# Attention A on eight banks: the order of the scores for maxima, the second scores and the values' transposes

## The diff under test

The maxima's steps 4 to 7 take four banks that steps 0 to 3 do not use, and steps 8 to 11 the first four again. The second scores start after all scores for maxima. The values' transposes go to another bank and stand between the two halves of tile 0's query projection; ScalarE copies them right after the keys. The later waits and bank tables follow from this, and chunks 10, 12 and 13 of the weights are cast one place later on ScalarE. The work done is the same. The diff:

```diff
--- before.py
+++ after.py
@@ -254,12 +254,13 @@
         q_bank_a = [t_bank, o_bank]
 
 
-        m_bank_a = [s_bank[0], s_bank[1], y_bank[0], y_bank[1], qk_bank, s_bank[0], s_bank[1], y_bank[0], qk_bank, s_bank[0],
-                    s_bank[1], y_bank[0]]
-        e_bank_a = [v_bank, t_bank, o_bank, y_bank[1], t_bank, y_bank[1], s_bank[0], s_bank[1], y_bank[0], o_bank, t_bank,
+
+        m_bank_a = [s_bank[0], s_bank[1], y_bank[0], y_bank[1], qk_bank, v_bank, t_bank, o_bank, s_bank[0], s_bank[1], y_bank[0],
                     y_bank[1]]
-        max_bank_a = [y_bank[1], y_bank[0]]
-        token_bank_a, head_bank_a, y_bank_a = [o_bank, s_bank[0]], [o_bank, s_bank[1]], [qk_bank, y_bank[0]]
+        e_bank_a = [qk_bank, v_bank, t_bank, o_bank, s_bank[0], s_bank[1], y_bank[0], qk_bank, t_bank, o_bank, s_bank[0],
+                    s_bank[1]]
+        vt_bank_a, max_bank_a = qk_bank, [y_bank[1], y_bank[1]]
+        token_bank_a, head_bank_a, y_bank_a = [y_bank[1], s_bank[0]], [v_bank, s_bank[1]], [qk_bank, y_bank[0]]
         qkp_bank = [qk_bank, v_bank]
 
 
@@ -568,6 +569,11 @@
                 act.wait_ge(kv_done_a, 1)
                 act.activation(k_a, kv_a, ACT.Identity, bias=strip_col(1), scale=strip_col(0))\
                    .then_inc(k_done_a, 1)
+                act.wait_ge(v_proj_a, TT)
+                act.wait_ge(zeroed_a, 2)
+                act.activation(v_a[:, :, :, 0:HSA], vt_bank_a[:, 0:TT * P].rearrange("p (t g n) -> p t g n", t=TT, g=KVA)[:, :, :, HSA:],
+                               ACT.Copy).then_inc(v_done_a, 1)
+                act.activation(v_a[:, :, :, SUM_AT], v_a[:, :, :, SUM_AT], ACT.Copy, bias=1.0).then_inc(v_done_a, 1)
                 for c in ACT_EARLY[0]:
                     split_high(c)
                 for i in range(GH // 2):
@@ -575,11 +581,6 @@
                     act.activation(q_half(1, i), q_psum(1, i), ACT.Copy, scale=strip_col(0)).then_inc(q_act_a, 1)
                 for c in ACT_EARLY[1]:
                     split_high(c)
-                act.wait_ge(v_proj_a, TT)
-                act.wait_ge(zeroed_a, 2)
-                act.activation(v_a[:, :, :, 0:HSA], v_bank[:, 0:TT * P].rearrange("p (t g n) -> p t g n", t=TT, g=KVA)[:, :, :, HSA:],
-                               ACT.Copy).then_inc(v_done_a, 1)
-                act.activation(v_a[:, :, :, SUM_AT], v_a[:, :, :, SUM_AT], ACT.Copy, bias=1.0).then_inc(v_done_a, 1)
                 for c in ACT_EARLY[2]:
                     split_high(c)
                 for m in range(NE):
@@ -1006,6 +1007,11 @@
                             pe.wait_ge(k_done_a, 1)
                         if n == 4:
                             pe.wait_ge(mask_done_a, 4)
+                            pe.wait_ge(v_done_a, 1)
+                        if n in (6, 7):
+                            pe.wait_ge(q_act_a, n - 5)
+                        if n == 11:
+                            pe.wait_ge(shifted_a, 1)
                         last_read = [i for i in range(n) if m_bank_a[i] is m_bank_a[n]]
                         if last_read:
                             pe.wait_ge(masked_a, last_read[-1] + 1)
@@ -1031,8 +1037,6 @@
                 def transpose_max(tile):
 
                     pe.wait_ge(masked_a, LAST_MAX[tile] + 1)
-                    if tile == 0:
-                        pe.wait_ge(early_in, 16)
                     for t in range(GH):
                         ins = pe.transpose(max_bank_a[tile][:, t * P:t * P + P], max_a[:, tile, t, :], ident)
                     ins.then_inc(max_psum_a, 1)
@@ -1041,16 +1045,6 @@
 
                     for m in ms:
                         tile, kt, _ = EXP_STEPS[m]
-                        if m == 0:
-                            pe.wait_ge(v_done_a, 2)
-                        if m in (1, 2):
-                            pe.wait_ge(q_act_a, m)
-                        if m == 3:
-                            pe.wait_ge(shifted_a, 1)
-                        if m == 8:
-                            pe.wait_ge(shifted_a, TT)
-                        if m == 9:
-                            pe.wait_ge(ot_done_a, 1)
                         exps = [i for i in range(m) if e_bank_a[i] is e_bank_a[m]]
                         maxima = [n for n in range(NM) if m_bank_a[n] is e_bank_a[m]]
                         if exps:
@@ -1072,7 +1066,8 @@
                 def weigh_groups(tile, kt, gs):
 
                     if kt == 0 and gs[0] == 0:
-                        pe.wait_ge(*((oh_done_a, tile) if tile else (v_done_a, 2)))
+                        pe.wait_ge(*((ot_done_a, 1) if tile else (v_done_a, 2)))
+                        pe.wait_ge(exp_a, 1 + 1)
                     for g in gs:
                         m = EXP_STEPS.index((tile, kt, g))
                         pe.wait_ge(exp_a, m + 1)
@@ -1084,7 +1079,7 @@
                 def transpose_to_tokens(tile):
 
                     pe.wait_ge(oh_done_a, tile + 1)
-                    pe.wait_ge(exp_a, (2, 6)[tile] + 1)
+                    pe.wait_ge(*((exp_a, 10 + 1) if tile else (shifted_a, TT)))
                     for t in range(GH):
                         ins = pe.transpose(token_bank_a[tile][:, t * P:t * P + P], ot_heads[:, tile, t * P:t * P + P], ident)
                     ins.then_inc(o_psum_a, 1)
@@ -1097,14 +1092,15 @@
 
                 def transpose_heads(tile):
                     pe.wait_ge(o_done_a, tile + 1)
-                    pe.wait_ge(exp_a, (2, 7)[tile] + 1)
+                    if tile:
+                        pe.wait_ge(exp_a, 11 + 1)
                     transpose_tile(o_a[:, tile, :], [head_bank_a[tile][:, k * P:k * P + P] for k in range(KC)], ot_psum_a)
 
                 def project_out_a(tile):
                     pe.wait_ge(ot_done_a, tile + 1)
                     if tile == 0:
                         pe.wait_ge(wo_a_in, 16)
-                    pe.wait_ge(*((exp_a, 8 + 1) if tile else (masked_a, 8 + 1)))
+                    pe.wait_ge(exp_a, (7, 6)[tile] + 1)
                     for k in range(KC):
                         ins = pe.matmul(y_bank_a[tile][:, 0:C], ot_a[:, tile, k, :], wo_a[:, k, :], start=(k == 0),
                                         stop=(k == KC - 1), skip_group_check=True)
@@ -1113,7 +1109,8 @@
                 def transpose_x1(tile):
                     pe.wait_ge(ln_done["a"], LN_COUNT * (tile + 1))
                     if tile == 0:
-                        pe.wait_ge(exp_a, 11 + 1)
+                        pe.wait_ge(exp_a, 8 + 1)
+                        pe.wait_ge(o_done_a, 1)
                     else:
                         pe.wait_ge(ht_lo_done, KC)
                         pe.wait_ge(o_done_a, TT)
@@ -1306,38 +1303,40 @@
                     ins.then_inc(q_proj_a, 1)
 
                 def transpose_v_a(tile):
+                    pe.wait_ge(early_in, 16)
                     pe.wait_ge(kv_done_a, 1)
-                    pe.transpose(v_bank[:, tile * P:(tile + 1) * P], kv_a[:, tokens(tile)], ident).then_inc(v_proj_a, 1)
-
-                for i in range(GH // 2):
-                    pe.wait_ge(q_in[i], 16)
-                    project_q_a(0, i)
+                    pe.transpose(vt_bank_a[:, tile * P:(tile + 1) * P], kv_a[:, tokens(tile)], ident).then_inc(v_proj_a, 1)
+
+                pe.wait_ge(q_in[0], 16)
+                project_q_a(0, 0)
+                transpose_v_a(0)
+                transpose_v_a(1)
+                pe.wait_ge(q_in[1], 16)
+                project_q_a(0, 1)
                 masks_of_maxima(range(0, 4))
                 scores_side_by_side(range(0, 4))
                 project_q_a(1, 0)
                 project_q_a(1, 1)
-                transpose_v_a(0)
-                transpose_v_a(1)
+                masks_of_maxima(range(4, 8))
                 transpose_max(0)
-                masks_of_maxima(range(4, 8))
                 scores_side_by_side(range(4, 8))
+                masks_of_maxima(range(8, 12))
+                scores_side_by_side(range(8, 12))
                 add_masks(range(0, 4))
                 scores_less_max(range(0, 4))
-                masks_of_maxima(range(8, 12))
-                scores_side_by_side(range(8, 12))
-                add_masks((4, 5))
+                add_masks(range(4, 8))
+                transpose_max(1)
                 weigh_groups(0, 0, range(0, 4))
-                add_masks((6, 7))
-                transpose_max(1)
+                scores_less_max(range(4, 8))
+                add_masks((8, 9))
                 transpose_to_tokens(0)
-                scores_less_max(range(4, 8))
+                add_masks((10, 11))
                 transpose_heads(0)
-                add_masks((8, 10, 9, 11))
                 scores_less_max(range(8, 12))
                 project_out_a(0)
                 weigh_groups(1, 0, range(0, 4))
                 weigh_groups(1, 1, range(0, 4))
-                keep_warm(o_bank, T)
+                keep_warm(t_bank, T)
                 transpose_to_tokens(1)
```

(6 more changed lines are left out.)

## What the kernel has to compute

```python
# layer 1, per batch element (T = C = 256, 16 heads of 16, 4 key/value heads)
q = (x @ Wq.T).reshape(b, t, 16, 16)...        # grouped: 4 query heads share one key head
k = (x @ Wk.T).reshape(b, t, 4, 16)...
v = (x @ Wv.T).reshape(b, t, 4, 16)...
att = jnp.einsum('bkgqd,bkjd->bkgqj', q, k) * 0.25
att = jnp.where(mask, att, -jnp.inf)           # causal, window of 128, plus the first 4 keys
att = softmax(att)
y = jnp.einsum('bkgqj,bkjd->bkgqd', att, v)
x = layernorm(x + y @ Wo.T)                    # "attention A" ends here
# layer 2: layernorm, rotary attention with 16 heads of 128 ("attention B"), residual,
# layernorm, mixture of 4 experts (top 2, gelu), residual, and a last layernorm
x = layernorm(x + ffn(x))
```

## The kernel as it stood

| what | value |
|---|---|
| time, median of 3 runs | 154.47 us (140.4 to 155.47) |
| the profiled execution's own time | 141.22 us |
| its span on the slowest core | 139.4 us (137.5 to 139.4 over the cores) |
| PE busy | 130.0 us, 93% |
| DVE busy | 91.7 us, 66% |
| ACT busy | 85.5 us, 61% |
| POOL busy | 79.5 us, 57% |
| share of PE in the chain that ended last | 80% |
| share of DVE in that chain | 11% |

### Profiler output for the unedited kernel

One profiled execution on the slowest core, in us unless ns is written; L12 is line 12 of the kernel. 1 busy time (PEld: TensorE's weight loads), 2 busy tenths in 40 slices (PEclk: granted clock), 3 DMA queues, 4 the chain that ended last, 5 costly groups with the idle time before them and its releaser, 6 DMA issues.

```text
span 139.4 us, 2980 instructions; the slowest of 8 cores (137.5 to 139.4 us)
## 1 busy us (share of the span) xinstructions
PE 130.0 (93%) x939; PEld 104.9 (75%) x939; DVE 91.7 (66%) x347; ACT 85.5 (61%) x255; POOL 79.5 (57%) x104
## 2 busy tenths in 40 slices
PE   5998998997999999999999998999999999999950
PEld 2587554333879989899999987778888888979840
DVE  1057647149665768879878953788976277688783
ACT  4168582796785215456655759866775478886820
POOL 4049986049899995997977885243533134020250
PEclk9999999999999988889999999999999999999999
DMA  3999899924687910000000004993000000000011
GB/s 102 212 281 316 188 263 255 311 63 110 165 189 185 240 51 0 5 0 0 2 5 0 2 0 121 288 296 129 0 5 0 2 5 0 2 0 5 0 36 39
DMA packets 6911, 13.51 MB, mean 97 GB/s; under 512 B 880, under 2 KB 2032, under 8 KB 6640
## 3 DMA queue, kind: packets, MB, share of 16 engines
q1 hardware_dynamic: 6608, 13.06, 33.7%
q10 hardware_dynamic: 288, 0.26, 0.9%
HBM read 13.05 MB, written 0.26 MB: 96 GB/s over the span
## 4 chain that ended last, share of the span: by engine, by line
PE 80%; DVE 11%; ACT 3%; issue 3%; POOL 0%; DVEq 0%; ACTq 0%
PE s_bank L1165 10%; PE t_bank L1176 5%; PE qk_bank L125 4%; DVE qk_ring L663 4%; PE o_bank L1195 3%; PE v_bank L125 3%; PE y_bank L125 3%; PE y_bank L127 3%; PE v_bank L127 3%; PE y_bank L126 3%; PE v_bank L126 3%; PE qk_bank L127 3%; PE qk_bank L126 3%; PE y_bank L1195 3%; PE s_bank L1289 3%
## 5 line engine op out<-in xcount | busy, mean ns | idle before, releaser
L413 POOL TENSOR_TENSOR w_lo<-stage,w_hi 128x512 fp32r<-128x512 f32 x24 | 30.0, 1284 | 14.9 <-ACT w_hi L472 14.9
L543 ACT ACTIVATE pt_b<-t_bank 128x128 f32<-128x128 f32 (+1 forms) x32 | 10.6, 330 | 20.5 <-PE t_bank L1176 20.4
L427 POOL TENSOR_TENSOR arena<-arena,rows_b 128x256 f32<-128x256 f32 x16 | 10.0, 622 | 19.0 <-DVE rows_b L755 19.0
L520 ACT ACTIVATE arena<-arena,rows_b 128x128 f32<-128x128 f32 (+1 forms) x32 | 14.4, 449 | 4.2 <-DVE rows_b L749 4.1
L749 DVE CUSTOM_DVE_ANT_0 arena<-s_bank,consts 128x128 f32<-128x128 f32 (+1 forms) x32 | 11.3, 353 | 8.6 <-issue 4.9
L438 POOL TENSOR_TENSOR rot<-qk_ring 128x384 f32<-128x384 f32 x16 | 16.1, 1008 | 0.0
L738 DVE SCALAR_TENSOR_TENSOR qk_ring<-qk_bank,cols,consts 128x256 f32<-128x256 f32 x32 | 13.2, 475 | 4.0 <-PE qk_bank L127 4.0
L420 POOL TENSOR_TENSOR w_lo<-stage,w_hi 128x256 fp32r<-128x256 f32 x16 | 11.7, 734 | 7.0 <-ACT w_hi L479 7.0
L472 ACT ACTIVATE w_hi<-stage 128x512 fp32r<-128x512 f32 x24 | 14.0, 634 | 1.2 <-DMA stage<-w_b_dram 1.2
L738 DVE SCALAR_TENSOR_TENSOR qk_ring<-v_bank,cols,consts 128x256 f32<-128x256 f32 x32 | 13.2, 474 | 0.0
L1176 PE MATMUL t_bank<-consts,arena 128*128 128x128 f32 x48 | 11.6, 295 | 0.6 <-ACT arena L527 0.5
(11 more groups left out here) (278 smaller groups left out, 387.4 us busy)
## 6 DMA issues: line engine op xcount, KB each, us to landing
stage<-w_b_dram SPq DMA_DIRECT2D x32, 256.0 KB, 5.7
arena<-w_moe_dram SPq DMA_DIRECT2D x2, 1024.0 KB, 9.8
qk_ring<-rows_dram SPq DMA_DIRECT2D x1, 640.0 KB, 4.7
consts<-consts_dram SPq DMA_DIRECT2D x1, 392.0 KB, 6.3
arena<-w_a_dram SPq DMA_DIRECT2D x2, 144.0 KB, 5.3
arena<-xt_dram SPq DMA_DIRECT2D x1, 256.0 KB, 4.1
xs<-x_dram SPq DMA_DIRECT2D x1, 256.0 KB, 6.2
arena<-w_out_a_dram SPq DMA_DIRECT2D x1, 256.0 KB, 6.3
```

The source lines that it names most:

```text
L413: pool.tensor_tensor(w_lo[:, region(c)], stage[c % NSTAGE][:, :], w_hi[:, region(c)].bitcast(F32), ALU.subtract).then_inc(w_lo_done, 1)
L520: act.activation(probs_b[:, i, 0:n], probs_b[:, i, 0:n], ACT.Exp, bias=neg_max_b[:, i:i + 1], scale=-1.0, accum_out=row_sum_b[:, i:i + 1]) ...
```

## Expected

It took TensorE, never idle from 35.83 to 48.00 us, to set the end. Savings of 1.90 and about 0.6 less about 0.2 gave 2.3 us in attention A, 2 to 2.3 off 141.22: 138.7 us, range 137.0 to 140.7.

## Timing with the edit

Faster: a run takes 0.86% less time than it did.

The changed kernel takes 139.25 us (median of 4 runs, 138.96 to 139.38). Against the kernel before, the ratio is 0.9914, 95% interval 0.9887 to 0.994: 0.9% faster, or 1.2 us of about 140.4. The medians of the kernel before, 154.47 of three runs and 147.45 with a fourth, contain executions in which some cores ran at a lower granted clock; the ratio leaves those out and rests on 140.40 and 140.44 us for the kernel before. The forecast was 138.7 us with a range of 137.0 to 140.7, so the time lies in the range, but the forecast gain of 2 to 2.3 us (2.5 between the profiled 141.22 and the forecast 138.7) is about twice the measured one.

The account below looks back on a forecast made before the run.

Parts of the forecast that it names:

- the forecast gain of 2 to 2.3 us: Whole kernel: time expected to come off the profiled 141.22 us.
- 1.90 us wait of VectorE: Attention A: VectorE's idle time before the last four maxima of query tile 1, forecast to vanish whole.
- 1.29 us wait: Attention A: VectorE's idle time before tile 1's first four maxima, of which about 0.6 us was forecast as saved.
- the cost of the values' transposes: Attention A's start: putting these transposes first was to cost about 0.2 us on the way to the first maxima.
- The step that failed: Attention A: tile 0's second scores come about 1.2 us later, but their exponentials overlap the remaining maxima.
- the gain of the maxima, 2.3 us: Attention A: tile 1's second scores near 21.9 instead of 24.24 us, first output projection about 26.1 instead of 28.32.
- hold back a share of it: Behind attention A: GpSimd, busy from 35.83 to 48.00 us, passes on only part, its end 1.7 us earlier.
- The rival of a slower kernel: TensorE's clock falls sooner or again, costing about 2.2 us; with delayed casts about 144 us; slower by over 2%: 0.08.

## Review

### Why the prediction was right in its direction and twice too large

**The main cause.** The new order takes 2.34 us off the maxima of tile 1, but attention A ends only 1.2 us earlier, because the work on tile 0 now comes last. Its second scores are made after all scores for maxima instead of between them, so its first exponential starts 8.87 us after the first reduction instead of 7.40. From there a chain runs through ScalarE's exponentials, the weighing, the copy, the transposes to tokens, VectorE's normalisation and the transposes back, and in TensorE's program order the last second scores of tile 1 stand behind that chain. That this work ends last is shown three times. One normalising multiplication more on tile 0, on a VectorE idle on both sides of it, lengthened the stretch from the first reduction to the first layernorm by 0.46 us, from 17.62 to 18.08. Moving tile 0's transposes to tokens one place earlier shortened it by 0.42 us, to 17.20. Starting tile 1's second scores 0.73 us earlier, at the price of a later weighing of tile 0, made it 0.54 us longer.

Two things are less sure. That the late exponentials are the root is read from the trace, as no run brought them forward; TensorE's program order has a share, for ScalarE's copy of the weighed heads ended at 24.24 us and the transposes that need it stood behind other work until 25.16. And of the 1.13 us that got lost between the addition of tile 1's maxima and the first layernorm, that one move gave back 0.42; no run gave back the other 0.71. It has the size of the later start of tile 1's second scores (0.73 us), but the kernel with both moves together was not run.

**The maxima: nearly right.** The forecast took the whole 1.90 us wait of VectorE and 0.6 of its 1.29 us wait as saved. The first is gone and the second is 0.36 us, 0.93 less, but VectorE's two waits for the transposes of the maxima grew by 0.20 and 0.39 us. In all the second addition starts 2.34 us sooner after the first reduction, where the forecast had 2.5 before the cost of the values' transposes.

**The values' transposes: the cost right, the saving behind it left out.** The forecast charged 0.2 us for putting them in front of the first maxima. They do cost 0.22 us in front of the first reduction (4.28 against 4.06 us from the first query projection). But with them and their copies put back behind the query projections, the masks of tile 1's first maxima wait for the copy, and the stretch from the first reduction to the first layernorm is 0.93 us longer. In this bank layout and order of copies their early place is worth 0.7 us.

**The step that failed.** The forecast said that tile 0's second scores come about 1.2 us later "but their exponentials then overlap the rest of the maxima", and so carried the gain of the maxima, 2.3 us, almost undiminished to the output projection, from 28.32 to about 26.1 us. The delay was seen and nearly right in size (1.47 us at the first exponential), but it was given no consequence. The overlap is real and beside the point: what follows those exponentials has to end before the last second scores. Step by step, the 2.34 us of the addition are 1.61 at the next second scores, since the weighing ahead of them waits for the late exponentials (1.65 us for eight instructions that took 1.06), 1.21 at the last second scores, behind tile 0's normalisation, for which TensorE waited 0.24 us, and its transposes, and 1.21 at the layernorm. Less the 0.22 at the start that is 1.0 us, where the forecast had 2.2 at the output projection.

The Trainium skill, "PSUM — Partial Sum Buffer", section "Engine vs sequencer instructions", says that TensorE's matmuls start and complete in program order while the other engines' queues are strictly first in, first out. The trace agrees: tile 1's maxima were added from 22.06 us on, 0.69 us long, and the scores that need them started only at 23.53, when the weighing listed ahead of them was through.

**The rest of the kernel: the gain is passed on.** The forecast let GpSimd, which makes the weights' low parts, hold back a share of it (its end 1.7 us earlier for 2.3 of gain). The distance from the first layernorm's addition to attention B's first projection is the same 5.98 to 6.00 us. From that addition to the end of the span it was 108.5 and 108.4 us on the two cores before that were granted 1.00 from 48 to 60 us, and 108.4 to 108.9 us, 108.6 on average, on the eight after. The lengthening by 0.46 us and the shortening by 0.42 us agree with the times, of one and of two executions: 139.66 us for the one and 138.57 and 139.04 for the other against 139.25. The whole-kernel gain of 1.2 us and the 1.0 us found in attention A agree within the spread of the runs. With ScalarE's casts put back in their old places GpSimd ended 0.43 us earlier and the time was 0.9937 of before, no better than the changed kernel's 0.9914. So little was held back behind attention A; one or two tenths of a microsecond stay open.

**The base.** The forecast subtracted from the profiled 141.22 us; its own gain of 2 to 2.3 us gives 138.9 to 139.2, and the 138.7 that it named is 0.2 below that. The other executions of that kernel which the comparisons use took 140.1 to 140.5 us. Four of the eight cores in the profiled one were granted 0.92 or 0.93 from 48 to 60 us and two 0.82. This higher start and the doubled gain partly cancel, which is why 138.7 us lies only 0.55 from the measured 139.25. That closeness is luck.

**The rival of a slower kernel**, TensorE's granted clock falling sooner or for a second stretch (about 144 us), did not happen: the granted clock of the changed kernel is 1.00 from 35.83 to 60 us on the profiled core, and in 48 to 60 us on all eight. Its price of 2.2 us for such a stretch looks too high. In the profiled execution before, the part from the first layernorm's addition to the end took 109.9 us on both cores granted 0.82 from 48 to 60 us and 108.5 and 108.4 on the two granted 1.00, about 1.4 us more.

### What to carry to other kernels

When a reorder lets one engine run through without waiting, write down for every product that it delays which instruction consumes it and where that consumer stands in each engine's list; a delay that "overlaps" something is free only if the chain behind it is not the next thing to end last. Once the old wait is gone, the place to look is the transpose or copy that sits one or two entries behind work that could as well follow it: here one such move gave 0.42 us. To compare small changes inside one stage, measure between two events of that stage on all cores; in both kernels compared here that distance agreed within 0.05 us over eight cores, while the start moves by a microsecond with the loads.

### What the runs showed of the hardware that was not expected

- The length from the first reduction of maxima to the first layernorm's addition hardly varies from core to core: 18.82 to 18.83 us on eight cores before, 17.61 to 17.66 after, while attention A's first query projection started up to 1.0 us apart. In the edited kernels single cores slipped by 0.1 to 2.8 us, where a weights' chunk landed late for a cast that stands ahead of a copy TensorE needs, the largest with the values' transposes put back (21.37 us against 18.55).
- A single engine's idle time says little about slack. VectorE was idle 3.05 us before and 2.66 us after tile 0's normalisation, and 0.45 us more work between the two came out at the end whole.
- GpSimd's end did not follow the casts: with the casts of chunks 10 to 13 back in their old, earlier places its first 24 low parts ended 34.96 us after the first reduction instead of 35.39, where 1.2 us had been expected, because it then waited 0.73 us for chunk 15.
